# Routing of a mixture of experts: batches of tokens routed one step of attention sooner, row numbers made by TensorE, rows normed by ScalarE

### Which function is being tuned?

```python
def _ffn(h, ...):                                   # S=16, B=256, H=128
    attn = causal_attention(_ln(h, ln1), qkv_weight)   # 16 heads of 8, over s; keys and values for 8 groups
    hidden = h + attn @ proj_weight.T
    x = _ln(hidden, ln2).reshape(-1, 128)           # 4096 tokens
    probs = softmax(x @ router_weight)              # 8 experts
    top_p, top_i = top_k(probs, 2); top_p /= top_p.sum(-1)
    cap = ceil(4096 * 2 / 8 * 1.25)                 # 1280 rows for each expert
    # a token that comes later than cap in its expert's queue is dropped
    y = gelu(rows_of_expert @ moe_w1) @ moe_w2      # 128 -> 512 -> 128, scaled by top_p, added back by token
    return hidden + y
x = x + 0.5 * _ffn(_layernorm(x))
x = x + _attn(_layernorm(x))
x = x + 0.5 * _ffn(_layernorm(x))
```

### What was edited?

The first two batches are normed, chosen and given their places one step of the attention loop sooner, and the last two after the loop, in an order that mixes them with the last products. The norm's application moves from VectorE to ScalarE; VectorE reads the logits from PSUM. A row's number in the queue becomes rank x 8 + expert instead of expert x 1280 + rank: TensorE makes it whole, with the constants 8 in place of 1, the expert's index added and the count of the batches before carried along, and find_places is three VectorE operations for every batch (it was on GpSimd for the first two). The queue is therefore read with a stride of eight rows. The sums over the keys are marked as transposes. Scatters go tile by tile instead of choice by choice.

```diff
-                pool.memset(before[:, :], 1.0)
+                pool.memset(before[:, :], float(E))
...
-                pool.iota(expert_base[:, :], [[CAP, E]], base=0, channel_multiplier=0,
+                pool.iota(expert_index[:, :], [[1, E]], base=0, channel_multiplier=0,
...
-                pool.memset(onesb[:, :], 1.0).then_inc(consts, 1)
+                pool.memset(onesb[:, :], float(E)).then_inc(consts, 1)
...
-            NORM = ROUTE = (11, 15, 19, 21)
-            RANK = (13, 17, 20, 22)
-            CHOOSE = (12, 16, 20, 22)
-            PLACE = (20, 22)
-            LAGS = RANK[-1] + 1
-            assert all(n == b // HALVES - 1 + 6 for n, (_, b) in zip(NORM, BATCH))
+            NORM, CHOOSE, PLACE = (10, 14), (11, 15), (12, 16)
+            assert all(n == b // HALVES + 4 for n, (_, b) in zip(NORM, BATCH)) and BATCHES == len(NORM) + 2
+
+            by_rank = queue.rearrange("(c p a e) f -> e c p a f", c=NCH, p=P, a=CH // P)
...
             def choose(chain, m):
                 dve, (a, b) = chain.engine, BATCH[m]
-                dve.wait_ge(lg_copied, m + 1)
-                lg, marked = logits[:, a:b, :], work[0][:, a:b, :]
-                for k in range(2):
+                dve.wait_ge(lg_ps, b // 4)
+                in_psum = plog[:, 0:(b - a) * E].rearrange("p (k e) -> p k e", e=E)
+                lg, marked = logits[:, a:b, :], marked_of[:, a:b, :]
+                for k, values in enumerate((in_psum, lg)):
 
                     top, r = tops[k][:, a:b], Z2[:, a:b, FIRST] if k == 0 else second[:, a:b]
-                    chain(dve.tensor_reduce(top, lg, AX.X, ALU.max))
-                    chain(dve.tensor_tensor(marked, lg, bcast(top, 2, E), ALU.is_equal))
+                    chain(dve.tensor_reduce(top, values, AX.X, ALU.max))
+                    chain(dve.tensor_tensor(marked, values, bcast(top, 2, E), ALU.is_equal))
                     chain(dve.tensor_tensor(marked, marked, bcast(rank_of[:, :], 1, b - a), ALU.mult))
                     chain(dve.tensor_reduce(r, marked, AX.X, ALU.max))
-                    chain(dve.tensor_tensor(picks[k][:, a:b, :], marked, bcast(r, 2, E), ALU.is_equal))
                     if k == 0:
-                        chain(dve.scalar_tensor_tensor(lg, picks[0][:, a:b, :], NEG, lg, ALU.mult, ALU.add))
-                dve.tensor_tensor(picked[:, a:b, :], picks[0][:, a:b, :], picks[1][:, a:b, :], ALU.add)\
-                   .then_inc(picked_ready, 1)
+                        chain(dve.tensor_tensor(picks[:, a:b, 0, :], marked, bcast(r, 2, E), ALU.is_equal))
+                        dve.scalar_tensor_tensor(lg, picks[:, a:b, 0, :], NEG, in_psum, ALU.mult, ALU.add)\
+                           .then_inc(lg_used, 1)
+                        dve.wait_ge(lg_used, m + 1)
+                dve.tensor_tensor(picks[:, a:b, 1, :], marked, bcast(r, 2, E), ALU.is_equal).then_inc(picked_ready, 1)
                 dve.tensor_tensor(gaps[:, a:b], tops[1][:, a:b], tops[0][:, a:b], ALU.subtract).then_inc(gap, 1)
                 dve.wait_ge(picked_ready, m + 1)
-                dve.wait_ge(gap, m + 1)
 
             def find_places(chain, m):
-                engine, (a, b) = chain.engine, BATCH[m]
-                places, spare, rk = work[0][:, a:b, :], work[1][:, a:b, :], ranks[:, a:b, :]
-                engine.wait_ge(counted_before, m + 1)
-
-                engine.wait_ge(ranks_copied, m + 1)
-                chain(engine.tensor_scalar(spare, rk, float(CAP), 4.0 * E * CAP, ALU.is_ge, ALU.mult))
...
+                dve, (a, b) = chain.engine, BATCH[m]
+                dve.wait_ge(rows_copied, m + 1)
+                chain(dve.tensor_tensor(picked_rows[:, a:b, :, :], picks[:, a:b, :, :],
+                                        bcast(rows_of[:, a:b, :], 2, 2), ALU.mult))
+                chain(dve.tensor_reduce(place[:, a:b, :], picked_rows[:, a:b, :, :], AX.X, ALU.add))
+                dve.tensor_copy(put_at[:, a:b, :], place[:, a:b, :]).then_inc(placed, 1)
...
                 def factors(m):
-                    norm_factors(ln2_chain, *BATCH[m], False)
-
-                def normalised(m):
-                    for j in range(*BATCH[m]):
-                        ins = dve.tensor_scalar(Z2[:, j, 0:D], H2[:, j, :], mean[:, j:j + 1], r0[:, j:j + 1],
-                                                ALU.subtract, ALU.mult)
-                        if j % 4 == 3:
-                            ins.then_inc(z2_ready, 1)
-
-                for i in range(LAGS):
+                    a, b = BATCH[m]
+                    for j in range(a, b):
+                        ins = dve.bn_aggr(mean_var[:, j, :], stats[:, j, :])
+                    ln2_chain(ins)
+                    ve = variances[:, 0, a:b]
+                    ln2_chain(dve.tensor_scalar(ve, mean_var[:, a:b, 1], EPS, None, ALU.add))
+                    inverse_sqrt(ln2_chain, r0[:, a:b], ve, newton[:, 0, a:b])
+                    dve.scalar_tensor_tensor(shift2[:, a:b], mean_var[:, a:b, 0], -1.0, r0[:, a:b],
+                                             ALU.mult, ALU.mult)\
+                       .then_inc(factored, 1)
+
+                for i in range(S + 2):
                     if i < S:
                         qk_product(i)
+                    due(CHOOSE, i, lambda k: choose(choice_chain, k))
+                    due(PLACE, i, lambda k: find_places(choice_chain, k))
                     due(NORM, i, statistics)
                     if 0 <= i - 3 < S:
                         pv_product(i - 3, 0)
...
                         centre(i - 1)
                     if 0 <= i - 3 < S:
                         pv_product(i - 3, 1)
-                    due(NORM, i, normalised)
                     if 0 <= i - 2 < S:
                         normalise(i - 2)
-                    due(CHOOSE, i, lambda k: choose(queue_chain, k))
-                    due(PLACE, i, lambda k: find_places(queue_chain, POOLED + k))
+
+                statistics(BATCHES - 2)
+                factors(BATCHES - 2)
+                pv_product(S - 1, 0)
+                pv_product(S - 1, 1)
+                choose(choice_chain, BATCHES - 2)
+                statistics(BATCHES - 1)
+                factors(BATCHES - 1)
+                find_places(choice_chain, BATCHES - 2)
+                choose(choice_chain, BATCHES - 1)
+                find_places(choice_chain, BATCHES - 1)
...
-                                        start=(t == 0), stop=(t == s))
+                                        start=(t == 0), stop=(t == s), is_transpose=True)
...
-                            pe.wait_ge(lg_copied, m)
-                            pe.wait_ge(ranks_copied, m)
+                            pe.wait_ge(lg_used, m)
+                            pe.wait_ge(rows_copied, m)
...
                 def rank(m):
+                    a, b = BATCH[m]
+                    n = b - a
+                    carry = expert_index[:, :] if m == 0 else rows_of[:, a, :]
+                    if m:
+                        pe.wait_ge(rows_copied, m)
                     pe.wait_ge(picked_ready, m + 1)
-                    pe.wait_ge(counted_before, m + 1)
-                    a, b = BATCH[m]
-                    mine = picked[:, a:b, :].rearrange("p n e -> p (n e)")
-                    out_ = plog[:, P:P + (b - a) * E]
-                    pe.matmul(out_, beforeb[:, :], mine, start=True, stop=False, skip_group_check=True)
-                    for d in range(1, b - a):
-                        pe.matmul(out_[:, d * E:], onesb[:, :], mine[:, 0:(b - a - d) * E], start=False, stop=False,
+                    out_ = plog[:, P:P + (n + 1) * E].rearrange("p (n e) -> p n e", e=E)
+                    pe.matmul(out_, ident[:, :], bcast(carry, 1, n + 1), start=True, stop=False,
+                              skip_group_check=True)
+                    for k in range(2):
+                        pe.matmul(out_[:, 0:n, :], beforeb[:, :], picks[:, a:b, k, :], start=False, stop=False,
                                   skip_group_check=True)
-                    pe.matmul(out_, onesb[:, :], bcast(picked_before[:, :], 1, b - a), start=False, stop=True,
-                              skip_group_check=True).then_inc(ranks_ps, 1)
-
-                for i in range(LAGS):
+                        for d in range(1, n + 1):
+                            ins = pe.matmul(out_[:, d:n + 1, :], onesb[:, :], picks[:, a:b + 1 - d, k, :],
+                                            start=False, stop=(k == 1 and d == n), skip_group_check=True)
+                    ins.then_inc(rows_ps, 1)
+
+                for i in range(S + 2):
                     if i < S:
                         reduce_heads(i)
+                    if 0 <= i - 4 < S:
+                        project(i - 4)
+                    if i >= S:
+                        due(CHOOSE, i, rank)
                     if 0 <= i - 3 < S:
                         sum_pv(i - 3, 0)
                     if i < S:
                         to_columns(i)
```

(182 more changed lines are left out.)

36 lines of the change are left out of this document (8 added, 28 removed).

### Where does the old version spend its time?

One profiled execution on the slowest core, in us unless ns is written; L12 is line 12 of the kernel. 1 busy time (PEld: TensorE's weight loads), 2 busy tenths in 40 slices (PEclk: granted clock), 3 DMA queues, 4 the chain that ended last, 5 costly groups with the idle time before them and its releaser, 6 DMA issues. The chain is left out here.

```text
span 1195.0 us, 23717 instructions
## 1 busy us (share of the span) xinstructions
PE 902.1 (75%) x7371; PEld 725.3 (61%) x7371; DVE 801.5 (67%) x2399; ACT 394.1 (33%) x736; POOL 472.5 (40%) x572
## 2 busy tenths in 40 slices
PE   2898979108999924669999999689797910999991
PEld 1556769107999922446666666446576810899991
DVE  5499998604555566768888887449999750455554
ACT  1733221102222202525555556573332110222220
POOL 1000078772545581324333334100018776355551
PEclk9989799558999966969999999889988955899996
DMA  8996011002322230542111111000001101232226
GB/s 148 174 236 174 1 32 42 32 24 77 107 73 84 73 141 1 167 125 57 56 54 54 55 55 30 1 1 1 1 1 39 35 28 44 57 104 76 69 71 211
DMA packets 106645, 84.01 MB, mean 70 GB/s; under 512 B 18286, under 2 KB 95830, under 8 KB 105040
## 3 DMA queue, kind: packets, MB, share of 16 engines
q1 hardware_dynamic: 88160, 66.08, 21.6%
q0 software_dynamic: 9216, 12.40, 3.3%
q10 hardware_dynamic: 9200, 4.66, 1.4%
HBM read 42.74 MB, written 46.73 MB: 75 GB/s over the span
## 5 line engine op out<-in xcount | busy, mean ns | idle before, releaser
L948 POOL DMA_INDIRECT answers<-prodQ,answer_at x160 | 155.3, 971 | 169.8 <-DVE prodQ L924 122.7
L883 ACT ACTIVATE prodQ<-pair 128x1024 f32<-128x1024 f32 x80 | 81.9, 1024 | 300.0 <-PE pair L845 300.0
L712 POOL DMA_INDIRECT queue<-Z,put_at x128 | 149.7, 1169 | 41.2 <-issue 37.8
L892 DVE TENSOR_SCALAR prodQ<-bank,lnp 128x256 f32<-128x256 f32 x80 | 43.5, 543 | 173.8 <-PE bank L834 173.8
L845 PE MATMUL pair<-prodQ 128*128 128x256 f32 x640 | 157.2, 390 | 2.8 <-DVE prodQ L892 2.1
L636 PEld LDWEIGHTS pair<-ident,prodV 128*128 128x128 f32 x1088 | 132.7, 200 | 43.4 <-DVE prodV L564 35.4
L855 PE MATMUL bank<-prodQ 128*128 128x128 f32 x1280 | 155.7, 275 | 0.0
L1131 DVE TENSOR_REDUCE kT<-bank 128x3 f32<-128x384 f32 x256 | 134.9, 552 | 30.4 <-PE bank L1123 23.8
L636 PE MATMUL pair<-ident,prodV 128*128 128x128 f32 x1088 | 143.0, 288 | 15.2 <-DVE prodV L564 15.2
L855 PEld LDWEIGHTS bank<-prodQ 128*128 128x128 f32 x1280 | 149.4, 192 | 0.1
L1369 POOL TENSOR_SCALAR_AFFINE_SELECT prodV<-prodV 128x512 f32<-128x512 f32 x128 | 81.5, 637 | 141.2 <-ACT prodV L1494 141.0
(11 more groups left out here) (210 smaller groups left out, 1745.6 us busy)
## 6 DMA issues: line engine op xcount, KB each, us to landing
queue<-blank SPq DMA_DIRECT2D x2, 5280.0 KB, 36.4
prodQ<-queue SPq DMA_DIRECT2D x80, 132.0 KB
answers<-blank SPq DMA_DIRECT2D x2, 4096.0 KB, 29.3
prodQ<-in_L_ffn_moe_w_dram SPq DMA_DIRECT2D x32, 256.0 KB, 3.1
prodQ<-q_parts SPq DMA_DIRECT2D x33, 128.0 KB
V<-answers SPq DMA_DIRECT2D x16, 256.0 KB, 6.9
kT<-answers ACTq DMA_DIRECT2D x16, 256.0 KB, 7.6
q_parts<-kT SPq DMA_DIRECT2D x16, 192.0 KB, 2.6
```

What stands on the lines that cost most here:

```text
L712: pool.indirect_dma_start(queue, bass.IndirectOffsetOnAxis(ap=put_at[k][:, j:j + 1], axis=0), Z2[:, j, :], None, bounds_check=E * CAP - 1, ...
L883: act.activation(hidden[q % 2].rearrange("p a b -> p (a b)"), st_ps[q % 2][:, :, :].rearrange("p a c -> p (a c)"), ACT.Gelu).then_inc(h_re ...
L948: pool.indirect_dma_start(answers, bass.IndirectOffsetOnAxis(ap=answer_at[q % NCH][:, a:a + 1], axis=0), ye[q % 2][:, a * D:(a + 1) * D], ...
```

### How fast was the old version?

| what | value |
|---|---|
| time, median of 3 runs | 1201.45 us (1194.74 to 1201.71) |
| the profiled execution: own time, span | 1196.9 us, 1195.0 us |
| busy: PE, DVE, ACT, POOL | 902.1, 801.5, 394.1, 472.5 us |
| 870 to 945 us: DVE, PE, POOL busy; clock | 71.10, 68.14, 43.40 us; 0.91 |
| 975 to 1012 us: DVE, PE, POOL busy; clock | 4.66, 0.00, 27.73 us; 0.50 |
| 231 to 270 us (first half): DVE, PE, POOL busy; clock | 6.15, 0.00, 29.20 us; 0.50 |
| 1012 to 1175 us (experts): DVE, PE, POOL busy; clock | 84.91, 154.35, 77.65 us; 0.96 |

### What was predicted before the run?

It took a VectorE-limited attention loop followed by GpSimd-limited scatters as the bound. Ending near 984.7 against 1010.0 gave 25 us per half, 50 in all, plus 1 per half from smaller terms: 1149 us, range 1130 to 1172.

### Did it help?

Change in run time: -1.2%.

| | median (us) | range | ratio to the kernel before, 95% interval |
|---|---|---|---|
| kernel before | 1201.58 | 1194.74 to 1203.55, 4 runs | |
| changed kernel | 1184.97 | 1181.41 to 1189.54, 4 runs | 0.9882 [0.9839, 0.9926] |

The account below looks back on a forecast made before the run.

Parts of the forecast that it names:

- the backlog of scatters on GpSimd: GpSimd's queue of row scatters outlasts attention; issuing 40 before attention ends should leave only batches 3 and 4.
- The first scatter: GpSimd, second half: places leave GpSimd and batches start a step sooner, so 870 to 880 us instead of 909.80.
- the last 24 scatters cost a fixed tail: GpSimd after attention: scatters of batches 3 and 4 take 30.5 us, plus 4.1 for the pass over X.
- the third batch would be placed near 950 us: After VectorE's last attention product at 941.4, statistics, choice, row numbers and their copy put the places near 950.
- The 8.6 us: Time allowed from VectorE's last attention product (941.4) to the third batch's places, for statistics, choice, row numbers and copy.
- The wait for logits: VectorE may wait for logits it now wants sooner; a cost inside the net 1 us per half in favour.
- the smaller terms: Norming on ScalarE, sums as transposes, VectorE's waits and its making of places: netted to 1 us per half in favour.
- The sums as transposes: Sums over keys on TensorE: passes halve; counted only within the net 1 us per half in favour.
- starting the first two batches a step sooner: Attention loop: batches of 24 and 16 scatters start one step sooner, so 40 are issued before attention ends.
- The other side named: Expert loads: two 528-byte pieces per partition instead of one of 1056; 0.7 us more per 80 chunks would leave 1205 us.

### Why was the prediction wrong?

The forecast was 1149 us (1130 to 1172), 52 us faster; it came out 16.6 us faster (1184.97). The direction was right; the size was off by a factor of three. The main cause: the change takes away the backlog of scatters on GpSimd, but its order of work on TensorE and VectorE gives the third of the four batches its row numbers so late that two thirds of the forecast gain are lost. With two reorderings of that work, and nothing else, the changed kernel took 1152.76 us. All times below are of the second half; the first behaves alike.

- **That the backlog of scatters on GpSimd set the end, and would stop doing so: right.** Before, the last 40 of 64 scatters ran back to back, and the third batch's places (its rows' numbers in the queues) waited 16.0 us for GpSimd (ready at 959.58, first scatter at 975.59). After, GpSimd stood idle for 12.88 us before the last 24. The first scatter was estimated at 870 to 880 us and came at 871.62, but only because the second half started 9.2 us sooner: counted from the start of the attention loop the estimate is 74 to 84 us, and it came at 84.8.
- **That the last 24 scatters cost a fixed tail: right.** From the third batch's first scatter to the first expert matmul it is 37.6 to 38.2 us in the kernel before, in the changed one and in all six variants of it. So what the routing costs the end shows in the time of that first scatter.
- **The step that failed: that the third batch would be placed near 950 us, 8.6 us after VectorE's last attention product (941.4).** Counted from the loop's start (795.96 us before, 786.79 after), that is 154.0 us; its scatters started at 172.5 (959.27 - 786.79). That is 18.5 us per half, 37 for both, and 1149 + 37 = 1186 is about the time measured. Two terms make it up. The last product was taken to end where it did before, 145.4 us after the loop's start, and ended at 154.9 (941.69 - 786.79): 9.5 us. From that product's end to the scatter 8.6 us were reckoned and 17.6 passed: 9.0 us.
- **The 8.6 us were too small for the kernel before, too.** There the way from the last product's end to the third batch's places was 18.2 us (941.39 to 959.58). The reckoning named statistics, choice, row numbers and their copy; it left out the turning of the normed rows and their logits on TensorE and ScalarE, for which VectorE stood idle 5.14 us before and after the change alike. An estimate from these rows: taking away the 16.0 us of backlog with all else as it was would give 32 us in both halves, some 1169 us, and not 1149.
- **Why the loop is longer: work moved into it and VectorE waits for logits.** The third batch's statistics and factors, moved ahead of the last product, are 4.9 us. The wait for logits was named among the smaller terms, all of which were netted to 1 us per half in the change's favour; it was 10.1 us per half (8.72 and 1.39) where the loop before had none. VectorE saved 5.5 us elsewhere. The kernel before asked for a batch's choice at the end of the step after its norm, and the changed one asks near that step's start; and TensorE now routes the batch ahead of the second sum over the keys, 14 us at a granted clock of 0.52 in which it alternates with ScalarE. With the choice a step later and the routing behind that sum the kernel took 1165.71 us. With the choice later alone it took 1179.15, as the wait just moved to the product that needs that sum (8.09 us). So the distance alone gives little; the routing's place alone was not tried, and neither was the norm back on VectorE, though its 4.72 us on ScalarE also stand ahead of the logits.
- **Why the way to the scatter is no shorter: the order on three in-order engines.** The third batch's row numbers stood behind the last 32 sums and the projection on TensorE, its places behind the fourth batch's statistics on VectorE, so that from the start of its choice to its first scatter 12.4 us passed. With the row numbers between the two last sums, and the places first, these were 6.1 us and the kernel took 1170.57 us.
- **Both together are the main cause.** With both reorderings the third batch's first scatter came 157.5 us after the loop's start: 15.0 of the 18.5 us per half are back, and the kernel took 1152.76 us, within the range given for the change itself. So the backlog could be taken away as forecast; what lost the gain was where the change placed the work.
- **The sums as transposes were undersized.** They too were among the terms netted to 1 us per half. With this one part undone the kernel took 1198.04 us, a ratio of 1.000 to the kernel before: they are worth 13 us in the changed kernel, some 6.5 per half, since the last sums stand between the choice and the row numbers (5.29 us instead of 10.27) and the loop up to the third choice is 5.6 us shorter. Without them the measured gain would be nil. What they would give in the kernel before, alone, was not tried.
- **That starting the first two batches a step sooner was needed to clear the backlog: not shown.** With norm, choice and places all a step later the kernel took 1190.93 us, and GpSimd still stood idle for 7.90 us ahead of the third batch. The 6 us by which the medians differ are not clear of noise (ratios to the kernel before 0.9909 to 0.9957 against 0.9839 to 0.9926); the waits for logits grew by 3.3 us per half.
- **The other side named, expert loads slowed by pieces of half the size: did not happen.** The first load took 2.52 us instead of 2.17, and the expert phase 182.4 us instead of 181.6.

### What carries over to other kernels?

When a change takes away a backlog, the new end is set by the last batch's own chain: walk it through each in-order engine, with what stands ahead of each of its instructions, before taking credit for the backlog. Work that alternates between two engines should stand behind whatever a third engine will need next, and its result should be asked for with enough work between. An operation on TensorE that looks like slack by its engine's busy share (27% idle here) costs its full length where it stands between a choice and its use: making the last sums 5.0 us shorter brought the third batch's first scatter 4.9 us nearer to its choice (12.5 us instead of 17.4).

### What did the runs show of the hardware?

Granted clock in the second half's loop before (796 to 942 us) and after (787 to 942): each row is the stretch, its length, busy time of the engines with instruction counts, granted clock, DMA share and GB/s.

```profile
796.00:942.00 146.00, 126.86 (x935) 97.07 (x936) 136.35 (x232) 42.65 (x128) 41.24 (x38) 0.89 0.04 13
```

```profile
787.00:942.00 155.00, 109.97 (x716) 74.01 (x716) 135.93 (x250) 55.50 (x156) 57.16 (x37) 0.81 0.06 19
```

TensorE has 17 us less to do and is granted a lower clock in the mean. How much of what halving the sums saved was paid back by that was not measured: with the sums as matmuls the clock was 0.85 and the kernel 13 us slower. The last 32 sums of the changed kernel show both levels of the clock, 1.2 and 2.4 GHz (0.50 and 1.00), with nothing but transposes on TensorE:

```profile
946.70:948.70 2.00, 2.00 (x11) 2.00 (x11) 1.64 (x8) 0.00 (x0) 0.00 (x0) 0.50 0.04 12
948.70:950.30 1.60, 1.60 (x11) 1.60 (x10) 0.90 (x5) 0.00 (x0) 0.00 (x0) 0.61 0.00 0
950.30:952.00 1.70, 1.63 (x15) 1.39 (x13) 0.00 (x0) 0.03 (x1) 0.00 (x0) 1.00 0.00 0
```

The clock rose from 0.50 to 1.00 while transposes ran, after a stretch of alternating with ScalarE. The Trainium skill's page "TensorE: Matmul & The Clock Gate", Part 4 (PE-mode transpose), says that full clock does not engage for transposes. Here it did, at 1.00 from 950.3 us on, and the measurement decides.

A float32 sum over keys took 0.12 us as a transpose at full clock (15 in 1.86 us) and 0.23 us as a matmul, which has two records (64 records in 7.31 us in the kernel before, at a granted clock of 1.00 too): about half.

Scatters are stretched while VectorE works on two large inputs: one took 4.76 us beside the pass over X (967.75 to 972.17 us on VectorE) and one 4.50 beside a product of q and the keys (886.36 to 890.77), where the usual one takes 0.98, and the 128 scatters took 177.1 us in all against 149.7 when more of them ran after attention. The Trainium skill's "GPSIMD Engine Reference", Key points, says that GpSimd shares its SBUF interfaces with VectorE and contends with its instructions of two SBUF inputs; the trace agrees, with 4.76 us against 0.98. It cost nothing in the loop here, as GpSimd stood idle for 12.88 us afterwards.
